# Two attentions and their values: unfolded values in the second, one stored copy of the folded values in the first

### Which function is being tuned?

```python
def attn0(q, kv_c):          # 16 heads, latent context of 64 rows, rope on the context
    kv_rope = kv_c * cos + rotate_half(kv_c) * sin
    q_r = einsum(q @ Wq.T, w_kc_q, W_qr); k_r = einsum(kv_rope, W_kr)
    attn = softmax(q_r @ k_r)
    return einsum(attn, kv_rope, w_kc_kv) @ Wo.T
...
def attn1(q, latent_kv):     # 16 heads of 32, causal
    qp = q @ Wq.T
    k, v = split(latent_kv @ Wkv_expand.T)
    attn = softmax(causal(qh @ kh.T / sqrt(32)))
    return (attn @ vh) @ Wout.T
...
x = x + attn0(ln(x), ctx);  x = x + ffn0(ln(x));  x = x + attn1(ln(x), ctx)
x = x + moe(ln(x))           # router over 64 experts, top 4, capacity 64, and a shared expert
```

### Which lines change?

In the second attention the values are no longer folded with the output weight. Each batch's value block (two copies, on both halves of the partitions) is split into block-diagonal pieces. Once the four row tiles of a group of heads have their turned probabilities, two units `o` make the attention's result turned (heads' dimensions by 512 rows), it is split, and four units `y` multiply it, by rows, with the split output weight. A batch's `o` of its second group, and its four `y`, are in the steps of the next batch; for the last batch they come behind the 32 steps.

In the first attention the folded value is stored once, unsplit. The main block loads it per pair of heads into a raw buffer, and new units `vsplit` split it there on ScalarE and VectorE. The fold stage no longer waits at its end for the stores; the main block's queue does before it loads them.

Buffers of the second attention and of the experts move, and the order of the experts' first loads changes with them.

```diff
@@ fold_block, ScalarE and VectorE
-                for c in range(2):
-                    act.wait_ge(v2_full, h * 2 + c + 1)
-                    act.copy(v2_hi[:, u, c, :], psum[:, banks(h) + 2 + c, :]).then_inc(v2_hi_done, 1)
...
-                for dst, src in ((v2_hi_d, v2_hi), (v2_lo_d, v2_lo)):
-                    act.dma_start(dst[h, :, :].rearrange("(c p) o -> p c o", p=P), src[:, u, :, :].bitcast(F32))\
-                        .then_inc(v2_stored[u], 16)
-            for u in range(NBUF):
-                act.wait_ge(v2_stored[u], H0 // NBUF * 32)
+                act.wait_ge(v2_full, h * 2 + 1)
+                act.copy(v2[:, u, 0, :], psum[:, banks(h) + 2, :]).then_inc(v2_done, 1)
+                act.wait_ge(v2_done, h * 2 + 2)
+                act.dma_start(v2_d[h, :, :].rearrange("(c p) o -> p c o", p=P), v2[:, u, :, :])\
+                    .then_inc(v2_stored[u], 16)
...
-                    dve.tensor_tensor(v2_lo[:, u, c, :], psum[:, banks(h) + 2 + c, :],
-                                      v2_hi[:, u, c, :].bitcast(F32), ALU.subtract).then_inc(v2_lo_done, 1)
+                dve.tensor_copy(v2[:, u, 1, :], psum[:, banks(h) + 3, :]).then_inc(v2_done, 1)
@@ main_plan, second attention's step
-    def step(g):
+    def step(t):
...
-        if g >= 0:
-            out.append(("v", *divmod(g, M)))
...
-        if g < STEPS - 4:
-            out += [("w", *divmod(g + 4, M))] if g > -3 else [("w", 0, 0), ("w", 0, 1)]
...
+        if t + 2 < STEPS:
+            out.append(("s", *divmod(t + 2, M)))
+        if t >= ST and t % ST == 0:
+            b, g = divmod(t // ST - 1, 2)
+            out += [("o", b, 2 * g), ("o", b, 2 * g + 1)]
+        if 0 <= t < STEPS:
+            out.append(("p", *divmod(t, M)))
+        if t + 2 < STEPS:
+            out.append(("soft", *divmod(t + 2, M)))
...
+        n = t - M - 1
+        if n >= 0 and n % M < ST:
+            out.append(("res", n // M, n % M))
...
+        if b >= 1 and r < ST:
+            out.append(("y", b - 1, r))
...
@@ main_plan, first attention's step
+        n, i = divmod(g + ST, ST)
+        if g >= -3 and n < 2 * NB:
+            out.append(("vsplit", *divmod(n, 2), i))
...
-    for g in range(-1, STEPS):
+    for g in range(-1, STEPS + ST):
         plan += step(g) + ending(g) + routing(g)
@@ main_block, TensorE
-            def values(b, m):
...
-                for i in range(PR):
-                    mm = three_pass(pe, acc[:, st, :], pt_hi[:, m % 2, i, :], pt_lo[:, m % 2, i, :],
-                                    v2[:, g * PR + i, 0, :], v2[:, g * PR + i, 1, :], g == 0 and i == 0,
-                                    g == 1 and i == PR - 1)
...
-            def fold_values(u):
...
-                pe.matmul(out, vbd[r, u[1], u[2] // 2, :, :].rearrange("p j l -> p (j l)"), wo[r, u[2] // 2, :],
-                          start=True, stop=True).then_inc(t_full, 1)
+            def two_values(u):
+                out = own_bank(u)
+                for j in range(2):
+                    mm = pe.matmul(out[j * L:(j + 1) * L, :], lat[:, u[1] * L:(u[1] + 1) * L], wkv[:, D:2 * D],
+                                   start=True, stop=True)
+                mm.then_inc(t_full, 1)
+            def values(u):
...
+                for j in range(2):
+                    hi, lo = (v[:, c, j:j + 2, :].rearrange("p z n -> p (z n)") for v in value_blocks(b))
+                    i = (2 * c + j) % PR
+                    mm = three_pass(pe, out, hi, lo, pt_hi[:, i, :], pt_lo[:, i, :], j == 0, j == 1)
+                mm.then_inc(t_full, 1)
+            def project(b, st):
...
+                for k in range(KT):
+                    mm = three_pass(pe, acc[:, st, :], ot_hi[:, k, r], ot_lo[k][:, r], wo_hi[:, k, :], wo_lo[:, k, :],
+                                    k == 0, k == KT - 1)
                 mm.then_inc(pv_done, 1)
@@ main_block, ScalarE and VectorE
+                elif kind == "vsplit":
+                    act.copy(v20_hi[:, g, i, :], v20_raw[:, i, :]).then_inc(v20_hi_done, 1)
...
+                    dve.tensor_tensor(v20_lo[:, g, i, :], v20_raw[:, i, :], v20_hi[:, g, i, :].bitcast(F32),
+                                      ALU.subtract).then_inc(v20_lo_done, 1)
```

More of the change, by code:

```diff
@@ L300, in _ @@
                                   a_hi[:, :, h * R0:(h + 1) * R0].bitcast(F32), ALU.subtract).then_inc(a_lo_done, 1)
[L301 to L304, removed]
-                    dve.tensor_tensor(v2_lo[:, u, c, :], psum[:, banks(h) + 2 + c, :],
-                                      v2_hi[:, u, c, :].bitcast(F32), ALU.subtract).then_inc(v2_lo_done, 1)
+                if h >= NBUF:
+                    dve.wait_ge(v2_stored[u], h // NBUF * 16)
+                dve.wait_ge(v2_full, h * 2 + 2)
+                dve.tensor_copy(v2[:, u, 1, :], psum[:, banks(h) + 3, :]).then_inc(v2_done, 1)
                 if 4 <= h < 4 + ST:
@@ L393, in feed_forward @@
         return out
-    def step(g):
+    def step(t):
         out = []
[L398 to L404, removed]
+        n = t - M - 2
         if n >= 0 and n % M < ST:
             out.append(("r_scale", n // M, n % M))
[L407 to L410, removed]
-        if g >= 0:
-            out.append(("v", *divmod(g, M)))
-        n = g - ST - 4
-        if n >= 0 and n % M < ST and n % HALF == 1:
-            out += [(kind, n // M, n % M // HALF) for kind in ("r_exp", "rc")]
-        if g < STEPS - 4:
-            out += [("w", *divmod(g + 4, M))] if g > -3 else [("w", 0, 0), ("w", 0, 1)]
[L418 to L425, removed]
@@ new lines, in step @@
+        if t + 2 < STEPS:
[7 more added lines that the diff above has]
+            out.append(("soft", *divmod(t + 2, M)))
+        b, r = divmod(t, M)
+        if 0 <= b < LAST:
+            out += [("x", b + 1, k) for k, lag in enumerate((0, 1, 1, 2)) if r == lag]
@@ new lines, in step @@
+        n = t - M - 1
+        if n >= 0 and n % M < ST:
+            out.append(("res", n // M, n % M))
+        if 0 <= b < LAST:
+            out += [("q", b + 1, i) for i, lag in enumerate((3, 4, 6, 7)) if r == lag]
+        out += {-2: [("q", 0, 2), ("a_scale", 1, 1)], -1: [("q", 0, 3), ("a_scale", 1, 2), ("a_scale", 1, 3)]}.get(t, [])
+        if b >= 1 and r < ST:
+            out.append(("y", b - 1, r))
+        if 0 <= b < LAST - 1:
+            out += [("a_stats", b + 2, st) for st, lag in enumerate((4, 4, 5, 5)) if r == lag]
+            out += [("a_scale", b + 2, st) for st, lag in enumerate((6, 6, 7, 7)) if r == lag]
@@ L426, in step @@
+        if 0 <= t < KT:
+            out.append(("wo", t))
+        out += {-1: [("vv", 0)], 0: [("vv", 1)], 1: [("vv", 2)], 6: [("zero", 6)], 7: [("vv", LAST)]}.get(t, [])
         return out
@@ L456, in routing @@
         out = []
-        for lag, kinds in ((4, ("rt",)), (3, ("r_w",)), (2, ("rl",)), (1, ("rx",)), (0, ("r_stats",))):
-            n = g - ST - 1 - lag
+        for lag, kinds in ((5, ("rt",)), (4, ("r_exp", "rc", "r_w")), (3, ("rl",)), (2, ("rx",)), (1, ("r_stats",))):
+            n = g - M - lag
             if n >= 0 and n % M < ST and n // M < NB:
                 b, st = divmod(n, M)
-                if lag < 2:
+                if lag <= 2:
                     out += [(kind, b, st) for kind in kinds]
@@ L476, in main_plan @@
         plan += feed_forward(b)
-    plan += step(-3) + [("dn", LAST, CT - 2)] + step(-2) + [("dn", LAST, CT - 1)]
-    for g in range(-1, STEPS):
+    plan += step(-2) + [("dn", LAST, CT - 2), ("dn", LAST, CT - 1)]
+    for g in range(-1, STEPS + ST):
         plan += step(g) + ending(g) + routing(g)
@@ L566, in main_block @@
     wq_hi, wq_lo = at("a_wq_hi", 16, [P, KT, D], F32R), at("a_wq_lo", 24, [P, KT, D], F32R)
-    v2 = at("a_v2", 32, [P, 2 * PR, 2, D], F32R)
+    pt_hi, pt_lo = at("a_pt_hi", 32, [P, PR, S], F32R), at("a_pt_lo", 40, [P, PR, S], F32R)
+    wo_hi, wo_lo = at("a_wo_hi", 48, [P, KT, D], F32R), at("a_wo_lo", 56, [P, KT, D], F32R)
+    wo_raw = at("a_wo_raw", 56, [P, KT, D])
     kbd = at("a_kbd", 64, [P, NB, 2, GR1, HG * L], F32R)
-    vbd = at("a_vbd", 96, [P, NB, KT, 2, L])
-    wo = at("a_wo", 104, [P, KT, D])
+    vb_hi, vb_lo = (at(n, kb, [P, NB - 1, KT, 3, 2 * HD1], F32R) for n, kb in (("a_vb_hi", 96), ("a_vb_lo", 105)))
+    vb3_hi, vb3_lo = (at(n, kb, [P, KT, 3, 2 * HD1], F32R) for n, kb in (("a_vb3_hi", 64), ("a_vb3_lo", 67)))
+    ot_hi = at("a_ot_hi", 168, [P, KT, S], F32R)
+    ot_lo = [at(f"a_ot_lo{c}", kb, [P, S], F32R) for c, kb in enumerate((114, 116, 176, 178))]
     q_hi, q_lo = at("a_q_hi", 128, [P, GR1, S], F32R), at("a_q_lo", 136, [P, GR1, S], F32R)
@@ L687, in main_block @@
         a_xr_ld = semaphores(*(f"xr_ld{st}" for st in range(ST)))
-        a_stored = semaphores(*(f"xr_stored{st}" for st in range(ST)))
+        a_stored = v2_stored
         (c_ld, zero_set, zero_stored, rn_done, top_done, idx_done, idxf_done, e_in, e_done, es_done, erc_done, w_done,
@@ L742, in main_block, with value_blocks @@
```

(159 more changed lines are left out.)

132 lines of the change are left out of this document (68 added, 64 removed), and 4 rows, old and new, of the table between.

### What did one profiled run look like?

The page is one execution under the profiler, slowest core; times in us unless marked ns, Lnnn a source line. Parts: engine busy times, 40 slices in busy tenths (PEclk is TensorE's granted clock), DMA queues, the critical chain, the costliest instruction groups (busy, mean ns, idle before and its releaser), DMA issues.

```text
span 1562.6 us, 18388 instructions
## 1 busy us (share of the span) xinstructions
PE 1469.1 (94%) x7064; PEld 1034.3 (66%) x7064; DVE 694.3 (44%) x1315; ACT 369.8 (24%) x659; POOL 394.9 (25%) x416
## 2 busy tenths in 40 slices
PE   6779999999999999999988999999899999999997
PEld 4548888888888888887766677777544444444444
DVE  3436666574435125227347777766311111111126
ACT  3233223233431222212413233332211111111110
POOL 1001111121225215116412423323312222222216
PEclk9889999998999999999989999999899999999999
DMA  7977346544312001001111530235689999999998
GB/s 248 361 264 165 75 113 150 150 121 137 86 59 69 21 27 54 1 27 41 55 34 31 185 102 34 91 138 210 244 291 392 399 399 398 398 390 398 398 398 313
DMA packets 121142, 291.69 MB, mean 187 GB/s; under 512 B 19296, under 2 KB 36704, under 8 KB 121056
## 3 DMA queue, kind: packets, MB, share of 16 engines
q1 hardware_dynamic: 96368, 240.44, 43.3%
q10 hardware_dynamic: 17808, 33.82, 5.7%
q0 software_dynamic: 6880, 16.26, 4.1%
HBM read 240.41 MB, written 50.07 MB: 186 GB/s over the span
## 4 chain that ended last, share of the span: by engine, by line
PE 76%; DVE 9%; issue 3%; POOL 2%; ACT 1%; DMA 1%; DVEq 0%; POOLq 0%; ACTq 0%
PE sc L1257 10%; PE tb L116 7%; PE tb L118 6%; PE tb L117 6%; PE acc L116 6%; PE acc L118 6%; PE acc L117 6%; PE acc L1235 5%; PE acc L1281 5%; PE sc L118 3%; PE sc L117 3%; PE sc L116 3%; PE acc L1231 2%; PE tb L1050 1%; PE tb L1168 1%
## 5 line engine op out<-in xcount | busy, mean ns | idle before, releaser
L927 POOL TENSOR_TENSOR f_h_lo<-f_h,f_h_hi 128x512 fp32r<-128x512 f32 x64 | 83.1, 1298 | 314.7 <-ACT f_h_hi L1470 314.7
L1819 DVE TENSOR_TENSOR e_h<-e_sg,sc 128x384 f32<-128x384 f32 x32 | 17.8, 555 | 236.2 <-PE sc L1257 236.2
L1728 DVE TENSOR_TENSOR f_h<-f_relu 128x512 f32<-128x512 f32 x64 | 53.5, 836 | 136.6 <-ACT f_relu L1466 131.4
L116 PE MATMUL tb<-f_xt_hi,up_hi 128*128 128x512 f32 x256 | 106.4, 416 | 3.6 <-DVE a_kbd L1759 2.5
L117 PE MATMUL tb<-f_xt_hi,up_lo 128*128 128x512 f32 x256 | 104.4, 408 | 0.0
L118 PE MATMUL tb<-f_xt_lo,up_hi 128*128 128x512 f32 x256 | 104.2, 407 | 0.0
L116 PE MATMUL acc<-dn_hi,f_h_hi 128*128 128x512 f32 x256 | 100.3, 392 | 0.4 <-POOL f_h_lo L927 0.4
L117 PE MATMUL acc<-dn_hi,f_h_lo 128*128 128x512 f32 x256 | 99.7, 389 | 0.0
L118 PE MATMUL acc<-dn_lo,f_h_hi 128*128 128x512 f32 x256 | 99.7, 389 | 0.0
L1281 PE MATMUL acc<-e_wd,e_ht 128*64 128x512 f32 x384 | 89.5, 601 | 8.2 <-DVE e_ht L1822 8.2
L111 POOL TENSOR_TENSOR e_carriers<-ident 1x1 f32<-1x1 f32 x62 | 23.1, 373 | 287.8 <-ACT e_y L1543 283.7
(11 more groups left out here) (259 smaller groups left out, 3382.3 us busy)
## 6 DMA issues: line engine op xcount, KB each, us to landing
e_wg<-in_L_ffn_w_gate SPq DMA_DIRECT2D x64, 768.0 KB, 18.9
e_wu<-in_L_ffn_w_up SPq DMA_DIRECT2D x64, 768.0 KB, 20.8
e_wd<-in_L_ffn_w_down SPq DMA_DIRECT2D x64, 768.0 KB, 19.2
v_hi_d<-f_v2hi ACTq DMA_DIRECT2D x16, 512.0 KB, 4.9
v_lo_d<-f_v2lo ACTq DMA_DIRECT2D x16, 512.0 KB, 6.4
z_v_hi<-v_hi_d SPq DMA_DIRECT2D x16, 512.0 KB, 6.7
z_v_lo<-v_lo_d SPq DMA_DIRECT2D x16, 512.0 KB, 10.2
o_part<-sums_d SPq DMA_DIRECT2D x16, 512.0 KB, 10.2
```

The costliest lines, as they stand in the source:

```text
L116: pe.matmul(out, l_hi, r_hi, start=first, stop=False)
L927: pool.tensor_tensor(h_lo[:, c % 2, :], h_f[:, :], h_hi[:, c % 2, :].bitcast(F32), ALU.subtract)\
L1728: dve.tensor_tensor(h_f[:, :], relu[:, :], relu[:, :], ALU.mult).then_inc(h_done, 1)
```

### How long did it take before?

| | us |
|---|---|
| time, median of 3 runs | 1564.54 (1564.14 to 1565.84) |
| profiled execution, its own time | 1564.48 |
| profiled execution, span of the trace | 1562.6 |
| TensorE (PE) busy | 1469.1 (94%) |
| VectorE (DVE) busy | 694.3 (44%) |
| GpSimd (POOL) busy | 394.9 (25%) |
| ScalarE (ACT) busy | 369.8 (24%) |
| DMA moved | 291.69 MB |

### Faster or slower?

The edit saved 1.2% of the run time.

| | before | after |
|---|---|---|
| time, median of 4 runs | 1565.19 us (1564.14 to 1565.90) | 1548.10 us (1540.80 to 1548.97) |
| ratio | | 0.9884, 95% interval 0.9857 to 0.9911 |
| span of the profiled execution | 1562.6 us | 1539.0 us |
| DMA moved | 291.69 MB | 274.90 MB |

The changed kernel is 17.1 us faster. Of the 16.8 MB that the DMA no longer moves, half are the fold's stores (50.07 MB written before, 41.68 after) and half the first attention's loads of the same values.

What follows compares the result with a forecast made beforehand. The prediction took DMA to bound the fold and TensorE the second attention, with VectorE close behind. 1564.5 - 13 (fold) + 2 (first attention) - 17 (second attention) = 1536.5 us; predicted 1537, 8 in 10 between 1518 and 1552.

Steps and rivals of the forecast that it cites:

- The fold was to give 13 us: Fold of the first attention, to about 108 us: DMA saturated, stores halve, some 8 MB or 21 us of DMA; 13 us off.
- The first attention was to lose 2 us: First attention: 32 more splits on ScalarE and VectorE while PE is busy all 20 us; 2 us charged.
- The second attention was to give 17 us: Second attention, bound by TensorE: 36 us less PE work, half the gain lost to VectorE, last batch's routing exposed; 17 remain.
- The end of the last batch: Second attention: last batch's results all come at its end, so its routing is no longer hidden beneath the values.
- the second wall: Second attention: VectorE loses 32 splits of 0.69 us, gains about three quarters as much; half of the gain is lost.
- The experts were to move forward unchanged: Experts' stretch behind the second attention: work unchanged, only starts earlier; no term in the sum.
- The strongest rival: VectorE holding back routing steps, last batch's bunched routing and first attention's splits outweigh savings: about 1570 us; slower given 0.05.

### Why was the prediction right in direction and wrong in two of its terms?

The forecast was 1537 us, faster; measured were 1548.1 us, 17.1 us less than before. The direction held, and so did the range of 1518 to 1552 us, but two terms erred in opposite directions: the first attention's part, forecast at 13 less 2 us, gave 9 us more, and the second's, forecast at 17, gave 20 us less. That the sum came within 12 us is in part luck.

**The fold was to give 13 us; its stretch became 21.5 us shorter.** The mechanism was the one forecast: the fold was held by its DMA bytes, and the change stores 8.4 MB less there. With the first attention's part of the change alone, the cost of its new splits included, the kernel took 1546.1 us where the kernel before took 1566.5. With nothing changed but half of the stores left out, and every split kept in the fold, it took 1544.9 against 1565.8. This is the main cause of the measured gain. The term was mis-sized: of 21 us of DMA time and the wait at the stage's end I allowed 13 us, but the last head's matmuls ended 16.4 us earlier (100.8 to 84.5 us) and the idle time to the main block's first transposition fell by 5.1 us (7.5 to 2.4). TensorE had 15.2 of 20 us of work while it starved, so it could follow nearly all that the DMA gave back.

**The first attention was to lose 2 us.** The stretch from its first transposition to the last feed-forward batch took 577.2 us in the changed kernel's trace and 580 to 582 in the other five kernels with the new splits, 575 to 576 in the two without. The cost is 1 to 7 us, so the term was rather too small; where it lies was not followed.

**The second attention was to give 17 us and gave none.** This step failed. It was to take 36 us of work from TensorE, of which VectorE would eat half. TensorE's part was even larger: in the trace, from the last feed-forward batch to the experts, its busy time fell from 416 to 367 us, by 49. The products with the probabilities fell as counted (by 96 matmuls, 32 three-pass products; the prediction calls the matmuls products), but each of the 32 foldings that go was two matmuls, not one: the trace before has 64 of them in 35.4 us, where 20 were counted. Yet that stretch only went from 449.4 to 445.8 us, and by the medians the whole change gains 17.1 us where its first-attention part alone gains 20.4. The stretch has three parts, cut at the first and at the last turned probabilities of the 32 steps:

| part (us) | before | after | after, without the two waits below |
|---|---|---|---|
| to the first turned probabilities | 152.0 | 137.2 | 138.8 |
| to the last | 249.0 | 250.8 | 235.7 |
| to the experts | 48.4 | 57.8 | 60.4 |

What stood against the gain:

- A wait that the prediction did not see. Part of the new result's low half lies over the row of zeros, so ScalarE waits for the 15.4 us store of that row before the first result, and TensorE stands idle 11.8 us behind it. With the row kept elsewhere the kernel took 1537.1 us, 11.0 less.
- An order that it did not read. The routing's scale moved to the head of the step, right behind its statistics, and VectorE waited 19.4 us in all for GpSimd's reciprocal root (1.6 before). With that one unit moved back behind the softmax the kernel took 1541.7 us, 6.4 less, with an interval that just overlaps the changed kernel's; with both edits 1532.2, 15.9 less (in the single traces the stretch from the last feed-forward batch to the experts shrank by 10.9).
- The end of the last batch, whose results all come behind the 32 steps. The prediction named it and left 1 us for it (half of 36 us is 18, and 17 remain). From the last turned probabilities to the experts it takes 47 to 48 us in the three traces with the old second attention and 58 to 61 in the five with the new one, some 10 to 12 us more; 60 value and output matmuls now stand there where 24 did. No run changed this part alone.
- VectorE's list, which the prediction did name as the second wall. With both waits away, leaving out 30 of the second attention's 32 row maxima, 21 us of VectorE's work in the softmax chain, brought 1517.0 us, another 15.2 less. So this list still bounds the steps; how much more than in the kernel before is not shown, as the maxima were not left out there.

With the two new waits away the second attention gives about 14 us (1546.1 with the first attention's part alone, 1532.2 with all of it and without the waits). That is near the 17 forecast, but from 49 us of saved work and a longer end, not from half of 36. As written, the two waits take all of it. They could be read ahead of time: the overlay and its semaphore, and the place of `r_scale`, are lines of the diff. TensorE's granted clock in this stretch also fell, from 0.95 to 0.92 as a mean, and no run separates what that cost.

**The experts were to move forward unchanged**, and did: 428.9 us from their first matmul to the end before, 429.2 after, 428.7 to 430.2 in the other runs.

The strongest rival, about 1570 us, was that VectorE and the last batch's bunched end cost more than the products save. Both costs are there and ate what the products saved (by the medians the second attention's part costs 3 us, which the noise covers); it is the fold's gain that makes the kernel faster. Stretches of single profiled executions differ by several microseconds: the unchanged second attention took 443.8 us in the run with half of the stores left out and 451.4 in the one with the first attention's part alone.

### What carries over to other kernels?

Look for a stage whose DMA engines are full while its matmul engine starves: here, 8.4 MB fewer stores, 21 us of DMA time, made the fold 21.5 us shorter, and the 32 splits moved into the first attention, where VectorE had idle time, cost 1 to 7. Count the matmuls of the trace and not those of the source: 32 foldings were 64. Before counting the products that a change saves, read its memory map and its unit order: a buffer laid over one that a slow store still reads, or a unit placed right behind the one that feeds it through another engine, cost 11.0 and 6.4 us here, against some 21 counted for the products. When work leaves the bounding engine, ask which in-order list the engine will wait for next, and read that engine's waits and not only its busy share.

### What did the runs show of the hardware?

Where TensorE had stood idle, its clock was lower too. In the stretch from the last feed-forward batch to the experts the mean granted clock fell from 0.95 to 0.92, and between 840 and 860 us, where the wait for the zeros ends, it was 0.67. Later, behind gaps in TensorE's work of which the last is 2.7 us long, the chain of the changed kernel shows a clock change in the middle of a row of equal matmuls of 512 columns:

```profile
1052.68 2.36 issue
...
1055.66 0.23 PE tb L117
1055.89 0.23 PE tb L118
1056.12 0.23 PE tb L116
1056.35 0.39 PE tb L117
1056.73 0.43 PE tb L118
1057.16 0.43 PE tb L116
```

The distance goes from 0.23 to 0.43 us, from the level of 2.4 GHz to that of 1.2 GHz, and is 0.23 again at 1061.6 us. The Trainium skill, "TensorE: Matmul & The Clock Gate", section "Wait — 56ns, not 53.3ns?", gives 215.7 ns from start to start at 512 columns when warm and 426.7 ns when cold; the trace's 0.43 us agrees with the cold figure, and its 0.23 us stands a little above the warm one.

Stores slowed loads that another engine had issued. In the changed kernel, with the fold's stores halved, the median time from issue to landing fell from 4.9 to 3.6 us for one of its weights and from 5.8 to 5.2 us for another, though nothing changed in those loads; with nothing but half of the stores left out it fell to 3.5 and 5.4 us. The Trainium skill, "DMA: Bandwidth & Descriptors", section "Issuing engines are not separate DMA queues", says that transfers of all issuing engines run on the same 16 DMA engines and interleave; the trace agrees.
